# A transformer block on one core: first chunk loaded by halves, step to attention reordered

**Trace summary.** How to read it: one execution, slowest core, us unless ns; L and a number is a source line. 1 busy time by engine, 2 the same in 40 slices (tenths; PEclk the granted TensorE clock), 3 DMA queues, 4 the chain that set the end, 5 groups by cost and what they waited for, 6 DMA issues and landing times.

```text
span 988.9 us, 18366 instructions
## 1 busy us (share of the span) xinstructions
PE 958.9 (97%) x6917; PEld 563.8 (57%) x6917; DVE 660.0 (67%) x1429; ACT 425.2 (43%) x838; POOL 100.9 (10%) x124
## 2 busy tenths in 40 slices
PE   7999889989999999999999999999999999999997
PEld 5777636465655656565564646464646464646544
DVE  5897877867668585766848484858585858575333
ACT  5777354353445344444433343434343433334232
POOL 1010110202020020201002020202020202010000
PEclk9999989999999999999999999999999999999999
DMA  7112011021210302121010203030202121111010
GB/s 243 44 64 75 12 65 42 3 86 22 87 22 10 96 0 85 21 64 22 24 51 14 77 8 84 9 77 13 72 23 62 34 51 42 22 42 22 1 22 21
DMA packets 16724, 45.29 MB, mean 46 GB/s; under 512 B 3504, under 2 KB 6320, under 8 KB 16688
## 3 DMA queue, kind: packets, MB, share of 16 engines
q1 hardware_dynamic: 14528, 36.95, 11.0%
q0 software_dynamic: 2160, 7.87, 5.0%
HBM read 28.56 MB, written 16.25 MB: 45 GB/s over the span
## 4 chain that ended last, share of the span: by engine, by line
PE 83%; DVE 11%; issue 3%; ACT 2%; DMA 0%; DVEq 0%; ACTq 0%
PE ffp L354 44%; PE wp L354 18%; PE yp L354 13%; PE yp L424 3%; DVE att L1062 3%; DVE att L1057 2%; PE wp L444 1%; DVE ln_stats L945 1%; DVE xt_lo L990 1%; PE acc L393 1%; DVE h_lo L940 1%; PE wp L370 1%; DVE att L1067 1%; PE wp L424 1%; ACT h_hi L750 0%
## 5 line engine op out<-in xcount | busy, mean ns | idle before, releaser
L354 PE MATMUL ffp<-h_hi,w 128*128 128x512 f16 x1024 | 388.8, 380 | 4.5 <-DVE h_lo L940 4.5
L354 PE MATMUL ffp<-h_lo,w 128*128 128x512 f16 x1024 | 388.1, 379 | 0.0
L940 DVE SCALAR_TENSOR_TENSOR h_lo<-ffp,h_hi 128x512 f16<-128x512 f32 x192 | 130.4, 682 | 212.2 <-ACT h_hi L750 212.2
L750 ACT ACTIVATE h_hi<-ffp 128x512 f16<-128x512 f32 x192 | 113.9, 593 | 274.0 <-PE ffp L354 273.9
L354 PEld LDWEIGHTS ffp<-h_hi,w 128*128 128x128 f16 x1024 | 100.0, 98 | 141.1 <-DVE h_lo L940 23.0
L354 PEld LDWEIGHTS ffp<-h_lo,w 128*128 128x128 f16 x1024 | 100.3, 98 | 111.0
L354 PE MATMUL yp<-w,h_hi 128*128 128x256 f16 x496 | 111.7, 275 | 4.5 <-DVE att L1067 4.5
L354 PE MATMUL yp<-w,h_lo 128*128 128x256 f16 x496 | 111.5, 274 | 0.0
L1062 DVE RECIPROCAL att<-att 128x512 f32<-128x512 f32 x32 | 107.2, 3351 | 0.5
L1391 POOL DMA_DIRECT2D out<-fo x15 | 13.4, 893 | 583.6 <-ACT fo L756 583.6
L734 ACT ACTIVATE v_f<-kv,pos_cols 128x264 f32<-128x264 f32 x128 | 56.7, 509 | 16.6 <-DVE kv L997 16.0
(11 more groups left out here) (182 smaller groups left out, 1438.7 us busy)
## 6 DMA issues: line engine op xcount, KB each, us to landing
xa<-x SPq DMA_DIRECT2D x16, 512.0 KB, 3.3
pos_rows<-pos_rows_in SPq DMA_DIRECT2D x16, 512.0 KB, 4.5
x1n<-x SPq DMA_DIRECT2D x16, 512.0 KB, 3.3
out<-x1n SPq DMA_DIRECT2D x15, 512.0 KB, 5.1
out<-fo POOLq DMA_DIRECT2D x15, 512.0 KB, 5.2
h_hi<-k SPq DMA_DIRECT2D x2, 512.0 KB, 6.3
qsc<-wkv_t SPq DMA_DIRECT2D x1, 512.0 KB, 5.8
h_lo<-k SPq DMA_DIRECT2D x1, 512.0 KB, 4.8
```

Of the source, the lines that this page charges most:

```text
L354: return nc.tensor.matmul(dst, lhs, rhs, start=start, stop=stop)
L750: nc.scalar.activation(dst, hidden_bank(n)[:], ACT.Relu).then_inc(s_hh, 1)
L940: return nc.vector.scalar_tensor_tensor(out=dst, in0=src, scalar=scalar, in1=hi, op0=sign_op, op1=ALU.subtract)
```

**Starting point.**

| | before |
|---|---|
| time, median of 3 runs (lowest to highest) | 991.25 us (991.18 to 991.31) |
| profiled execution, its own time | 990.57 us |
| span of the profile | 988.9 us |
| mean granted TensorE clock, share of full | 0.993 |
| TensorE products busy | 958.9 us (97%) |
| VectorE busy | 660.0 us (67%) |
| ScalarE busy | 425.2 us (43%) |
| chain that ended last | PE 83%, DVE 11%, issue 3%, ACT 2% |

**Computes.**

```
q, k = relu(xn @ Wq.T + bq), relu(xn @ Wk.T + bk)      # xn = layernorm(x)
v = xn @ Wv.T + bv
q_, k_ = [q*sin, q*cos], [k*sin, k*cos]                # by position, in each head
kv = sum_n k_[n] v[n];   z = 1 / max(q_ . sum_n k_[n], 1e-4)
x = x + layernorm(((q_ @ kv) * z) @ Wo.T + bo)
h = s0 * (concat(xn2, -xn2) @ sign(k0));  h = 2*relu(h) # xn2 = layernorm(x)
h = s1 * (h @ sign(k1));                  h = 2*relu(h)
x = x + layernorm(s2 * (h @ sign(k2)))
```

**Patch.** The first chunk of x comes in two DMAs of two tiles each, and its statistics are taken half by half. ScalarE normalises tiles 0 and 1 of this chunk, VectorE tiles 2 and 3, and the high part of the key-value weights is written by VectorE. In the projection of a chunk TensorE starts when the low part of the first half of the inner dimension (k = 0) is there, and waits for the second before the products of k = 1. In the step, tiles 0 and 1 of chunk 9 (`NB + 1`) are projected ahead of the feed-forward of chunk 0, with 8 idle products there where 24 were; attention of chunk 2 stands before `layer1(0, 4)` rather than after it, and the output projection of chunk 1 behind it; the lists of ScalarE and VectorE in the step are put in another order. The loops from feed-forward of chunk 1 on are as before.

```diff
@@ -194,7 +194,9 @@
         s_first = sem("first_loads")
         s_scales = sem("scales_loaded")
         s_late = sem("late_loads")
+        s_x0 = (sem("x0_low_loaded"), sem("x0_high_loaded"))
         s_xa = sem("xa_loaded")
+        s_wkvh = sem("wkv_hi_ready")
         s_xr = sem("xr_loaded")
         s_rows = sem("pos_rows_loaded")
         s_free = sem("fo_free")
@@ -295,7 +297,9 @@
                 sp.wait_ge(s_xn2, c * T + T)
                 sp.dma_start(dst, x1n[:].rearrange("p t e -> p (t e)")).then_inc(s_x1, 16)
 
-            sp.dma_start(xa[:].rearrange("p t e -> p (t e)"), x_c[0]).then_inc(s_xa, 16)
+            for i in range(2):
+                m = slice(2 * i * E, (2 * i + 2) * E)
+                sp.dma_start(xa[:].rearrange("p t e -> p (t e)")[:, m], x_c[0][:, m]).then_inc(s_x0[i], 16)
             sp.dma_start(ident[:], ident_d).then_inc(s_ident, 16)
             sp.dma_start(wkv_f, wkv_t.rearrange("(k p) f -> p k f", p=P)).then_inc(s_wkvf, 16)
             sp.dma_start(wq_f, wq_t.rearrange("(k p) f -> p k f", p=P)).then_inc(s_first, 16)
@@ -353,11 +357,13 @@
             def mm(dst, lhs, rhs, start, stop):
                 return nc.tensor.matmul(dst, lhs, rhs, start=start, stop=stop)
 
-            def passes(dst, pairs, acc_open=False):
+            def passes(dst, pairs, acc_open=False, second=lambda: None):
 
                 last = None
                 n = 0
-                for (lh, ll), (rh, rl) in pairs:
+                for i, ((lh, ll), (rh, rl)) in enumerate(pairs):
+                    if i == 1:
+                        second()
                     for u, v in ((lh, rh), (lh, rl), (ll, rh)):
                         last = mm(dst, u, v, n == 0 and not acc_open, n == 3 * len(pairs) - 1 and not acc_open)
                         n += 1
@@ -377,12 +383,12 @@
                     passes(banks[h][:], [((wq_hi[:, k, m], wq_lo[:, k, m]), (xt_hi[:, k, :], xt_lo[:, k, :]))
                                       for k in range(KE)]).then_inc(s_qp, 1)
 
-            def project_kv(a, t, banks):
+            def project_kv(a, t, banks, second=lambda: None):
                 if t >= len(banks):
                     pe.wait_ge(s_kv, a * T + t - len(banks) + 1)
                 m = slice(t * P, (t + 1) * P)
                 passes(banks[t % len(banks)][:], [((xt_hi[:, k, m], xt_lo[:, k, m]), (wkv_hi[:, k, :], wkv_lo[:, k, :]))
-                                      for k in range(KE)]).then_inc(s_kvp, 1)
+                                      for k in range(KE)], second=second).then_inc(s_kvp, 1)
 
             def sum_kv(a, t):
                 pe.wait_ge(s_kr, a * T + t + 1)
@@ -501,8 +507,8 @@
 
             def project(a, late):
 
-                pe.wait_ge(s_xtl, a * KE + KE)
-                project_kv(a, 0, wide)
+                pe.wait_ge(s_xtl, a * KE + 1)
+                project_kv(a, 0, wide, lambda: pe.wait_ge(s_xtl, a * KE + KE))
                 project_kv(a, 1, wide)
                 if not late:
                     pe.wait_ge(s_wlo, 2)
@@ -551,35 +557,40 @@
             scaled(1)
             attend(1, acc)
             pe.wait_ge(s_ob, KE)
-            idle_products(24, ffp[0])
+            idle_products(8, ffp[0])
             pe.wait_ge(s_xtl, (NB + 2) * KE)
+            pe.wait_ge(s_ob, KE)
+            project_kv(NB + 1, 0, ffp)
             transpose_x2(0)
+            project_kv(NB + 1, 1, ffp)
             pe.wait_ge(s_ffw, 6)
             pe.wait_ge(s_x2l, KE)
-            for n in range(8):
+            pe.wait_ge(s_kv, (NB + 1) * T + 1)
+            hidden(0, 0, w0, x2_hi, x2_lo, KE)
+            pe.wait_ge(s_kv, (NB + 1) * T + 2)
+            for n in range(1, 8):
                 hidden(0, n, w0, x2_hi, x2_lo, KE)
             layer1(0, 0)
+            project_kv(NB + 1, 2, wp)
+            project_kv(NB + 1, 3, wp)
+            layer1(0, 1)
             pe.wait_ge(s_den, 8)
             open_acc()
             sums(NB)
-            project_kv(NB + 1, 0, wp)
-            project_kv(NB + 1, 1, wp)
-            layer1(0, 1)
-            project_kv(NB + 1, 2, wp)
-            project_kv(NB + 1, 3, wp)
             layer1(0, 2)
             pe.wait_ge(s_kv, (NB + 2) * T)
             project_q(NB + 1)
             layer1(0, 3)
             pe.wait_ge(s_q, (NB + 2) * KE)
+            pe.wait_ge(s_att, 2 * KE)
+            scaled(2)
+            attend(2)
+            layer1(0, 4)
+            pe.wait_ge(s_den, 12)
             project_o(1)
             sums(NB + 1)
-            layer1(0, 4)
+            layer1(0, 5)
             pe.wait_ge(s_ob, 2 * KE)
-            scaled(2)
-            attend(2)
-            layer1(0, 5)
-            pe.wait_ge(s_den, 12)
             transpose_x(NB + 2)
             layer1(0, 6)
             pe.wait_ge(s_xtl, (NB + 3) * KE)
@@ -768,9 +779,10 @@
             act.wait_ge(s_zero, 3)
             nc.scalar.activation(table[:], eps_col[:], ACT.Sqrt)
             std(ln_a, 0)
-            norm_x(0)
-            act.wait_ge(s_wkvf, 16)
-            nc.scalar.activation(wkv_hi[:], wkv_f, ACT.Copy).then_inc(s_whi, 1)
+            act.wait_ge(ln_a.s_nmr, 1)
+            for t in range(2):
+                nc.scalar.activation(xn[:, t, :], xa[:, t, :], ACT.Identity, bias=ln_a.nmr[:, t:t + 1],
+                                     scale=ln_a.rstd[:, t:t + 1]).then_inc(s_xn, 1)
             split_x(0)
             act.wait_ge(s_first, 16 * FIRST_LOADS)
             nc.scalar.activation(wq_hi[:], wq_f, ACT.Copy).then_inc(s_whi, 1)
@@ -820,22 +832,21 @@
             norm(ln_2, 0, ob, x1n, s_xn2)
             split_x2(0)
             scale_v(NB, 3, 0)
-            for n in range(0, 9):
+            for n in range(0, 10):
                 hidden(0, n)
+            split_att(1, 0)
             scale_v(NB + 1, 0, 1)
             scale_v(NB + 1, 1, 1)
-            hidden(0, 9)
-            split_att(1, 0)
+            hidden(0, 10)
+            keep_q(NB + 1, 1)
             scale_v(NB + 1, 2, 1)
             scale_v(NB + 1, 3, 1)
             split_att(1, 1)
-            hidden(0, 10)
-            keep_q(NB + 1, 1)
+            hidden(0, 11)
             std(ln_a, NB + 2)
             norm_x(NB + 2)
-            hidden(0, 11)
+            hidden(0, 12)
             std(ln_o, 1)
-            hidden(0, 12)
             norm(ln_o, 1, ob, ob, s_on)
             hidden(0, 13)
             split_x(NB + 2)
@@ -844,14 +855,14 @@
             hidden(0, 14)
             norm(ln_2, 1, ob, x1n, s_xn2)
             scale_v(NB + 2, 0, 2)
+            scale_v(NB + 2, 1, 2)
             std(ln_a, NB + 3)
-            scale_v(NB + 2, 1, 2)
+            hidden(0, 15)
+            scale_v(NB + 2, 2, 2)
+            scale_v(NB + 2, 3, 2)
             norm_x(NB + 3)
-            hidden(0, 15)
+            split_x2(1)
             split_att(2, 1)
-            scale_v(NB + 2, 2, 2)
-            split_x2(1)
-            scale_v(NB + 2, 3, 2)
             hidden(1, 0)
             keep_q(NB + 2, 2)
             split_x(NB + 3)
@@ -977,7 +988,7 @@
                 shift(ln, n, ln.rstd[:])
 
             def moments_x(a, ts=range(T)):
-                dve.wait_ge(s_xa, a * 16 + 16)
+                dve.wait_ge(s_xa, a * 16)
                 moments(ln_a, [xa[:, t, :] for t in range(T)], ts)
 
             def norm_x_stats(a):
@@ -1124,15 +1135,27 @@
 
             def split_w(n):
                 lo, full, hi = ((wkv_lo, wkv_f, wkv_hi), (wq_lo, wq_f, wq_hi), (wo_lo, wo_f, wo_hi))[n]
-                dve.wait_ge(s_whi, n + 1)
+                if n == 0:
+                    dve.wait_ge(s_wkvh, 1)
+                else:
+                    dve.wait_ge(s_whi, n)
                 nc.vector.tensor_tensor(lo[:], full, hi[:].bitcast(F32), ALU.subtract).then_inc(s_wlo, 1)
 
             nc.vector.memset(zero_w[:], 0.0).then_inc(s_zero, 1)
             nc.vector.memset(zero_l[:].bitcast(U32), 0).then_inc(s_zero, 1)
             nc.vector.memset(eps_col[:], EPS_LN).then_inc(s_zero, 1)
             nc.vector.memset(kv[:, :, NP:2 * NP, PW:VW], 1.0).then_inc(s_zero, 1)
-            norm_x_stats(0)
+            for i in range(2):
+                dve.wait_ge(s_x0[i], 16)
+                moments(ln_a, [xa[:, t, :] for t in range(T)], (2 * i, 2 * i + 1))
+            variance(ln_a, 0)
             scale_shift(ln_a, 0)
+            dve.wait_ge(ln_a.s_nmr, 1)
+            for t in range(2, T):
+                nc.vector.tensor_scalar(xn[:, t, :], xa[:, t, :], ln_a.rstd[:, t:t + 1], ln_a.nmr[:, t:t + 1],
+                                        ALU.mult, ALU.add).then_inc(s_xn, 1)
+            dve.wait_ge(s_wkvf, 16)
+            nc.vector.tensor_copy(wkv_hi[:], wkv_f).then_inc(s_wkvh, 1)
             split_w(0)
             split_x(0)
             dve.wait_ge(s_first, 16 * FIRST_LOADS)
@@ -1188,63 +1211,59 @@
             bias_o(0, ffp)
             bias_kv(NB, 3, spare)
             scale_shift(ln_o, 0)
-            relu_k(NB, 0)
-            relu_k(NB, 1)
-            split_x(NB + 1)
```

(49 more changed lines are left out.)

**After the run.** Change in run time: -0.31%.

The changed kernel takes 987.86 us (median of nine runs, 986.30 to 989.72) against 991.18 us (989.72 to 992.36) before: ratio 0.9969, 95% interval 0.9960 to 0.9978, about 3.3 us faster. The prediction was 982.5 us, 978.5 to 987.0.

What follows compares the result with a forecast made beforehand. The prediction took TensorE to be busy nearly throughout, with VectorE the limit in the step. Savings of 2.2 (first chunk), 3.0 (projection loop) and net 3 (step) made 8.2 us, plus perhaps 0.5 of clock: 982.5 us, range 978.5 to 987.0.

Steps and rivals of the forecast that it cites:

- the first chunk's gain of 2.2 us: First chunk, load of x to first product: overlapped statistics 0.4, normalisation split over two engines 1.0, high weight part on VectorE 0.8.
- busy nearly without a break: Outside the three changed places TensorE hardly idles, so time saved ahead of it should reach the end almost one for one.
- start on half k = 0: Projection loop: TensorE's 4.9 us of waits for the low half of x, in eight stretches, shrink by about 3.0 us.
- 5.2 us were forecast: Gain by the end of the projection: 2.2 us from the first chunk and 3.0 us from the projection loop.
- the wait at chunk 1 as shorter by 0.65 us: Projection loop: starting on half k=0 saves at most one VectorE operation, about 0.65 us, in each wait.
- the six short ones behind it: Projection loop: TensorE's shorter waits for the low half of x, nearly all expected to go; the longest wait was 1.6 us.
- The step, forecast at a net 3 us: Step: savings of over 9 us from reordered work, less new waits of some 6 us, leaving net 3 us.
- VectorE stays the limit: Step: VectorE's reciprocals (3.26 us) and key-value biases stand in one queue, which was expected to cause new waits.
- where 6 were expected: Step: new waits of some 6 us expected at chunk 10's tiles and layer 2, from VectorE's queue.
- the two us forecast there: Step: eight idle products and one key-value tile take about two us less than 24 idle products' 6.33 us.
- The clock, forecast to give 0.5 us back: Whole kernel: some lost clock regained, perhaps 0.5 us, on top of the 8.2 us from the three changed places.

**Why the prediction was wrong.**

The direction was right. The forecast was 982.5 us, 8.7 us less than before; 3.3 us came (987.86 us).

**Main cause: the first chunk's gain of 2.2 us was taken as lasting, and it does not reach chunk 2.** The prediction took TensorE to be busy nearly without a break behind the first chunk, so that time saved ahead of it would reach the end almost one for one, and it put nothing for the load of the next chunk. The size of the gain was right: with the first chunk's change alone the first product came 2.05 us earlier (10.71 against 12.76 us), and 2.65 us earlier (10.11) in the changed kernel, where the start on half k = 0 helps it. But the next chunk's x is loaded into the same buffer and is issued once chunk 0 is normalised. Before, that was at 9.33 us, and the load took 3.7 us. In the changed kernel it was issued earlier, at 7.80 us, took 6.4 us and landed later, at 14.2 us against 13.0. TensorE, done earlier with chunk 0, waited 1.77 us ahead of chunk 1's transposes, where it had not waited before, and, after those, 0.97 us for its split (1.57 before); then the granted clock went down (0.66 of full speed on average over 22 to 27 us, part of it at the lower of the two levels, 1.2 GHz), and twelve products took 4.61 us where 3.02 were needed. The new wait and the clock cost 1.77 + 1.59 = 3.4 us.

With the first chunk's change alone the kernel took 991.55 us, ratio 1.0004 (0.9992 to 1.0015), and the projection ended 1.1 us later than before. With x of chunk 1 loaded early into its own buffer, the same change took 989.21 us (ratio 0.9983, 0.9971 to 0.9994), its projection ended 2.3 us earlier than before, and the clock stayed up. So the wait for chunk 1's x, with the clock that falls behind it, is what took the gain. By the end of the projection 5.2 us were forecast and 1.4 came; 3.3 of the 3.8 us missing are this part's (2.2 forecast, 1.1 lost). It is not the whole miss: the changed kernel with the same early load took 986.16 us, still 3.7 us above the forecast.

Why the load took longer is open in part. With the loads behind it, those of the feed-forward weights, held back until it had landed, it still took 5.05 us. From 9.0 to 11.25 us, while it was under way, the changed kernel's DMA engines moved only 17 to 72 GB/s (377 just before), so full engines are not the whole reason. The Trainium skill, page "DMA: Bandwidth & Descriptors", section "Queues, rings and completion order", says that each DMA engine consumes descriptors in the order of its ring. By that x of chunk 1 also waits for the loads issued ahead of it; the trace agrees so far as a delay is left when those behind it are held back, 5.05 us against 3.7, and no run here takes the loads ahead of it away alone.

**The start on half k = 0, forecast at 3.0 us, came to less.** It brought 2.5 us by the end of the projection (104.41 to 101.89 us when added to the first chunk's change) and, in time, 1.4 us with overlapping intervals. The forecast took the wait at chunk 1 as shorter by 0.65 us and the six short ones behind it as gone whole. From chunk 2's first product to chunk 7's, five passes of the loop went from 55.35 to 53.88 us in the changed kernel: 0.29 us each, for waits shown as 0.41 to 0.44. Where the rest went was not followed up.

**The step, forecast at a net 3 us, came to 2.3 us by the medians.** VectorE stays the limit, as said, and TensorE's new waits ahead of chunk 10's tiles, the transposes and feed-forward of chunk 1 sum to 5.7 us, where 6 were expected. What was missed is a wait of 2.8 us ahead of chunk 9's first tile: 8 idle products took 1.9 us, and VectorE's split of chunk 9 was not there. The idle products, this wait and the first tile took 1.90 + 2.82 + 1.96 = 6.7 us where 24 idle products had taken 6.33, so the two us forecast there (2.7 by the prediction's own rows) did not come. One profile of each kernel cannot price the step: from the mask on the key-value sums, where the projection ends, to attention of chunk 3 it took 127.7 to 129.8 us in the four profiles with the old order and 125.8 to 128.9 us in the three with the new one and no further idle products; the changed kernel's own profile is the 128.9.

**The clock, forecast to give 0.5 us back, gave nothing that shows.** The mean granted clock was 0.994 in most executions of the changed kernel and 0.993 in the profile of before. Idle products in three waits of the step did not lower the median either (987.72 us); the clock read 1.00 in both stretches looked at, 0.66 and 0.77 in the changed kernel's profile, but it also read 1.00 behind the 2.8 us wait in the profile of the changed kernel with the feed-forward loads held back, which has no idle products added. What the clock costs is seen between executions of the changed kernel itself: 986.30 us at a mean clock of 0.997, 987.61 to 988.40 us at 0.994, 989.67 and 989.72 us at 0.992.

By the medians the first chunk gave +0.3, the halves -1.4 and the step -2.3 us. These add up to the total because each is measured from the one before; the intervals of the three ratios reach 0.9 to 1.5 us to either side, so the last two are rough. The 5.4 us missing are then some 2.5 of the first chunk, 1.6 of the halves in time, 0.7 of the step and 0.5 of the clock.

What stays open: how the miss outside the first chunk is shared by the halves, the step and the clock. The early load's gain reached the end nearly whole: 2.3 us at the end of the projection are 2.0 us in time with the first chunk's change alone, 1.8 us are 1.7 us in the changed kernel (986.16 us, ratio 0.9942, 0.9924 to 0.9960).

**What to carry to other kernels.**

When the first stage is shortened, follow the chain through the second: its input has a load of its own, and where that is bound to a free buffer or queued among the weights, the gain can end in a wait for it. Price a wait of TensorE not only by its length but by the products behind it. Before a change is credited with a better clock, compare several executions: one profile of each kernel can differ in it by chance. In the projection loop here, a wait read from the trace was an upper bound for what removing it brought.

**What the runs showed of the hardware.**

In the changed kernel two waits of 1.77 and 0.97 us with eight transposes between them were followed by the lower clock in the first microseconds of chunk 1; the three other profiles with the late load and no loads held back read 0.66 there too. Behind a wait of 1.57 us at the same place, before and in the first chunk's change with the early load, the clock stayed at 1.00. The length of a wait alone does not decide it: behind 2.8 us ahead of chunk 9's first tile the clock read 0.66 from 131 to 136 us in the changed kernel, and 1.00 from 124 to 136 us where the feed-forward loads were held back. At the lower clock products of 128x512 in the split 32-bit format start 0.43 us apart instead of 0.23 us.

The Trainium skill, page "TensorE: Matmul & The Clock Gate", Part 1, has the clock throttled by default and released by activity; the trace agrees, with 0.66 after the waits at chunk 1 and 1.00 from 27 to 103 us, where TensorE was busy for 74.5 of 76 us.
